# Cross attention: order of a turn on TensorE and ScalarE, and the tile loop written out

### What does this kernel compute?

```python
kvx = jnp.einsum('bsi,oi->bso', cond, w_kv_x)          # cond: (16, 1601, 256)
kx, vx = jnp.split(kvx, 2, axis=-1)
kx = _ln(kx.reshape(b, sc, g, d), kxln_w, kxln_b)
vx = vx.reshape(b, sc, g, d)
scores = jnp.einsum('bsghd,btgd->bghst', qx, kx) / np.sqrt(d)
p = jax.nn.softmax(scores, axis=-1)
xout = jnp.einsum('bghst,btgd->bsghd', p, vx).reshape(b, s, nh * d)
```

### What was edited?

Three things change in `cross_attend`. In TensorE's list `oa -1` comes ahead of `m 3`, and the first piece of this turn's product, `pv 0 0`, moves from behind `m 6` to a place between `m 4` and `tr 3`; the other pieces of that product move up with it, so that `pv 0 2` stands ahead of `tr 6` instead of behind it. In ScalarE's list `raw 4` moves behind `tr 2` and `oa -1`. VectorE's list stays. And on all five engines the loop over tiles 1 to 6 becomes straight code, with the tile number a constant.

```diff
         ORDER = [("sc", 0), ("m", 0), ("oa", -2), ("tr", 0), ("m", 1), ("pv", -1, 0), ("ob", -2), ("pv", -1, 1),
-                 ("sc", 1), ("pv", -1, 2), ("pv", -1, 3), ("m", 2), ("tr", 1), ("m", 3), ("oa", -1), ("tr", 2), ("m", 4),
-                 ("tr", 3), ("m", 5), ("ob", -1), ("tr", 4), ("m", 6), ("pv", 0, 0), ("tr", 5), ("pv", 0, 1), ("tr", 6),
-                 ("pv", 0, 2), ("qb",), ("pv", 0, 3)]
+                 ("sc", 1), ("pv", -1, 2), ("pv", -1, 3), ("m", 2), ("tr", 1), ("oa", -1), ("m", 3), ("tr", 2), ("m", 4),
+                 ("pv", 0, 0), ("tr", 3), ("m", 5), ("ob", -1), ("tr", 4), ("m", 6), ("pv", 0, 1), ("tr", 5), ("pv", 0, 2),
+                 ("tr", 6), ("qb",), ("pv", 0, 3)]
         ACT_ORDER = [("raw", 0), ("sq", 0), ("oa", -2), ("exp", 0), ("tr", 0), ("raw", 1), ("sq", 1), ("raw", 2), ("tr", 1),
-                     ("raw", 3), ("exp", 1), ("raw", 4), ("tr", 2), ("oa", -1), ("sq", 2), ("tr", 3), ("sq", 3),
+                     ("raw", 3), ("exp", 1), ("tr", 2), ("oa", -1), ("raw", 4), ("sq", 2), ("tr", 3), ("sq", 3),
                      ("raw", 5), ("sq", 4), ("tr", 4), ("raw", 6), ("sq", 5), ("sq", 6), ("tr", 5), ("tr", 6), ("qb",)]
...
-            tile(0)
-            with pe.Fori(1, TILES - 1) as t:
+            for t in range(TILES):
                 tile(t)
-            tile(TILES - 1)
```

More of the change, by code:

```diff
@@ L951, in tile @@
                             load_rows(b + 2, jj)
-            tile(0)
-            with sp.Fori(1, TILES - 1) as t:
+            for t in range(TILES):
                 tile(t)
-            tile(TILES - 1)
             store(TILES - 1)
@@ L1024, in tile @@
                             convert_piece(jj, slot, b + 1, n)
-            tile(0)
-            with gp.Fori(1, TILES - 1) as t:
+            for t in range(TILES):
                 tile(t)
-            tile(TILES - 1)
         @block.scalar
@@ L1120, in tile @@
                         part(t, j, o)
-            tile(0)
-            with act.Fori(1, TILES - 1) as t:
+            for t in range(TILES):
                 tile(t)
-            tile(TILES - 1)
             for o in (("oa", -2), ("oa", -1)):
@@ L1398, in tile @@
                         part(t, j, o)
-            tile(0)
-            with v.Fori(1, TILES - 1) as t:
+            for t in range(TILES):
                 tile(t)
-            tile(TILES - 1)
             for o in (("on", -2), ("oa", -2), ("ob", -2), ("on", -1), ("oa", -1), ("ob", -1)):
```

### What did one profiled run look like?

One profiled execution on the slowest core, in us unless ns is written; L12 is line 12 of the kernel. 1 busy time (PEld: TensorE's weight loads), 2 busy tenths in 40 slices (PEclk: granted clock), 3 DMA queues, 4 the chain that ended last, 5 costly groups with the idle time before them and its releaser, 6 DMA issues. The chain is left out here.

```text
span 2936.3 us, 51489 instructions
## 1 busy us (share of the span) xinstructions
PE 2280.6 (78%) x17490; PEld 1745.2 (59%) x17490; DVE 2048.6 (70%) x4338; ACT 1274.2 (43%) x2258; POOL 1367.0 (47%) x773
## 2 busy tenths in 40 slices
PE   2466553898989889889988988988999885657665
PEld 0244342677777677767767767776777764535442
DVE  8888874767777577766756767677677773756665
ACT  4545541555455455545545545454555542011111
POOL 2466563556656456565655646656556552000000
PEclk8778765999999999999999999999999997778876
DMA  2010113435444354453544535345354325310100
GB/s 101 15 44 21 43 43 111 87 72 112 79 100 101 60 119 83 89 101 66 112 73 98 109 60 119 78 94 101 66 112 76 80 54 136 122 36 1 36 4 4
DMA packets 593337, 221.60 MB, mean 75 GB/s; under 512 B 546288, under 2 KB 580544, under 8 KB 591936
## 3 DMA queue, kind: packets, MB, share of 16 engines
q1 hardware_dynamic: 593088, 218.38, 34.7%
HBM read 64.18 MB, written 17.83 MB: 28 GB/s over the span
## 5 line engine op out<-in xcount | busy, mean ns | idle before, releaser
L71 PE MATMUL x_kc<-x_wk,x_ctxT 128*128 128x256 f16 x4992 | 679.3, 289 | 64.0 <-DVE x_wv L1265 37.7
L71 PE MATMUL x_ox<-x_ctxp,x_pt 128*128 128x256 f16 x4992 | 614.3, 274 | 0.7 <-DMA x_pt<-x_ph 0.7
L71 PEld LDWEIGHTS x_kc<-x_wk,x_ctxT 128*128 128x128 f16 x4992 | 494.5, 103 | 188.9 <-ACT x_kraw L1056 71.5
L1056 ACT ACTIVATE x_kraw<-x_kc 128x512 f32<-128x512 f32 (+1 forms) x448 | 254.0, 567 | 703.4 <-PE x_kc L71 696.7
L1314 DVE SCALAR_TENSOR_TENSOR x_kT<-x_tp,x_hv,x_kT 128x512 f16<-128x512 f32 (+1 forms) x448 | 317.8, 709 | 326.2 <-ACT x_kT L1075 325.3
L71 PEld LDWEIGHTS x_ox<-x_ctxp,x_pt 128*128 128x128 f16 x4992 | 482.5, 98 | 55.3 <-issue 0.9
L990 POOL TENSOR_TENSOR x_kn<-x_kraw,x_rk 128x2304 f32<-128x2304 f32 x64 | 311.7, 4870 | 391.1 <-DVE x_rk L1297 391.1
L1005 POOL TENSOR_TENSOR x_ph<-x_pb,x_ph 128x1601 f16<-128x1601 f32 x128 | 414.7, 3240 | 23.8 <-POOL x_ph L1002 23.8
L1156 PE MATMUL x_tp<-x_ident,x_kn 128*128 128x128 f32 x1664 | 275.5, 287 | 155.7 <-DVE x_onT L1350 147.3
L1002 POOL TENSOR_SCALAR x_ph<-x_pb 128x1601 f16<-128x1601 f32 x128 | 196.4, 1534 | 423.1 <-ACT x_pb L1102 423.1
L1075 ACT ACTIVATE x_kT<-x_tp,x_hv 128x512 f16<-128x512 f32 (+1 forms) x448 | 292.8, 653 | 176.5 <-PE x_tp L1156 176.3
(11 more groups left out here) (214 smaller groups left out, 2825.4 us busy)
## 6 DMA issues: line engine op xcount, KB each, us to landing
x_stage<-in_ctx SPq DMA_DIRECT2D x16, 896.0 KB, 5.8
x_stage<-in_ctx SPq DMA_DIRECT2D x16, 640.0 KB
scr_q<-a_qxT SPq DMA_DIRECT2D x8, 1024.0 KB, 3.9
x_qs<-scr_q SPq DMA_DIRECT2D x16, 512.0 KB, 4.6
scr_core<-a_catc SPq DMA_DIRECT2D x8, 512.0 KB, 2.6
x_pt<-x_ph SPq DMA_TRANSPOSE x256, 3.8
scr_x<-x_catx SPq DMA_DIRECT2D x8, 512.0 KB, 3.3
f_cat<-scr_core SPq DMA_DIRECT2D x8, 512.0 KB, 5.6
```

The costliest lines, as they stand in the source:

```text
L71: last = pe.matmul(out, lhs[i], rhs[j], start=start and n == 0, stop=stop and n == len(parts) - 1)
L1056: act.activation(kraw[:, 4 * i:4 * i + n // P, :].rearrange("p n d -> p (n d)"), kc[:, 0:n], ACT.Copy).then_inc(kraw_ready, 1)
```

### How long did it take before?

| what | value |
|---|---|
| time, median of 3 runs | 2932.82 us |
| profiled execution: its own time | 2938.19 us |
| profiled execution: span | 2936.3 us |
| mean granted TensorE clock | 0.885 |
| PE, DVE, ACT, POOL busy over the span | 2280.6, 2048.6, 1274.2, 1367.0 us |
| in the 300 us from 1200 to 1500: PE, DVE, ACT, POOL busy | 263.93, 204.55, 150.15, 165.60 us |
| in the same 300 us: granted clock, DMA share | 0.95, 0.45 |

### Did it help?

Change in run time: -3.8%.

The kernel after takes 2816.86 us (median of 4 runs, 2811.42 to 2824.52) against 2930.51 us for the kernel before beside it: a ratio of 0.9615, 95% interval 0.9581 to 0.9649, or 113 us less (103 to 123). The forecast was 2750 us with a range of 2685 to 2850.

The account below looks back on a forecast made before the run. TensorE was taken to bound the cross attention; 2933 us less 155 (2.5 us net over about 62 turns) less 30 (five loop returns) gave about 2750 us, 8 times in 10 between 2685 and 2850.

Parts of the forecast that it names:

- The pause and what shortens it: TensorE's wait ahead of the fourth key transpose: 2.38 us less 1.3 (product piece) and 0.5 (ScalarE copy) leaves 0.6 us idle.
- The clock: Behind TensorE's pause in each turn: so short a pause leaves the clock up, which returns another 1.3 us.
- The step that failed: In the cross attention: TensorE bounds it, so filling its pause and keeping its clock up saves 3.1 us a turn.
- 0.6 us given back: VectorE's unchanged list: key-norm chain and normalising come closer to the end, delaying the next turn's first output transpose and maximum.
- The length of a turn: In the cross attention: TensorE's large wait comes 53 times in 1600 us, so a turn lasts about 30.2 us.
- The 155 us forecast for the lists: Reordered lists in the cross attention: net 2.5 us a turn over about 62 turns, 155 us.
- The loop: The tile loop's five returns: stop and slower scores cost about 6.5 us each; straight code saves 30 us.
- The way to the other side: Early product piece stops TensorE 1 to 2 us longer, straight-code fetches stop engines: about 3000 us; slower by over 0.3%, 0.06.

### Why was the prediction right in direction and range, with a gain of 183 us forecast and 113 measured?

The main cause of the measured outcome: TensorE's pause of 2.38 us a turn, ahead of the fourth key transpose, was shortened enough that the granted clock no longer fell behind it, and the five loop returns went. With straight code alone the kernel took 2908.5 us; with straight code and ScalarE's copy of the raw keys moved behind the output's evacuation, nothing else, 2818.6 us; with straight code and only the product pieces moved, 2830.6; the full change took 2816.9. The clock over 600 to 2200 us went from 0.96 to 1.00 between the first two, and a tile of eight turns from about 239 to 227.5 us. So each of the two ways to shorten the pause was enough alone, and together they bought hardly more.

Point by point:

- **The pause and what shortens it.** The forecast put the pause at 2.38 - 1.3 (a product piece in it) - 0.5 (the earlier evacuation) = 0.6 us; it measured 0.48. Both terms were about right: with the copy on ScalarE moved alone the pause was 1.79, with the piece in it alone 1.07.
- **The clock.** The forecast gave 1.3 us for every turn. A turn with the clock down is up to 1.5 us longer (30.15 against 28.63), but behind the same pause the clock was down in only part of the turns: in 33 of 56 without a return in the kernel before, and in 45 of 61 with straight code and the old lists, which makes about 45 x 1.5 / 61 = 1.1 us a turn. This is most of what the lists gained on straight code, 1.5 us a turn (29.9 to 28.4); the turns at full clock gave the other 0.4.
- **The step that failed: TensorE's idle time is not what a turn is made of.** The forecast started from "TensorE bounds the cross attention" and counted the filled pause as time, less 0.6 us given back. Of the 1.9 us taken from the pause, 1.2 came back in small waits: TensorE's waits without the loop's were (126.3 + 13.6 + 0.9) / 53 = 2.66 us a turn before and 111.5 / 56 = 1.99 after; the pause fell from 2.38 to 0.48, so the rest rose from 0.3 to 1.5. In place of the 1.2 us forecast (1.3 + 0.5 - 0.6), the shorter pause itself was worth about 0.5 us a turn, the difference between turns at full clock. Taking the product piece out of the pause again cost 11 us where 80 us of idle time came back (2827.5 us), and kernels with pauses of 1.8, 1.1 and 0.5 us differed by 14 us in no order.
- **The length of a turn.** The forecast read 30.2 us from 53 waits in 1600 us, which counts the time of the loop's returns in. The turns without a return took 28.6 to 30.8 us (the first, 27.6), 29.7 on average.
- **Where it went.** For the 0.6 us that it took back the forecast named the keys' root and normalising at the end of VectorE's list, and was half right. The path runs from the root to GpSimd's normalising (5.05 us), which holds up VectorE's 128 by 1 add behind the maximum until it ends, and so the exponential and the output's split of the next turn. Two Newton steps for three gave 33 us (2784.3); the add and its neighbour as operations with a scalar operand gave 44 (2772.9). No run has both, so whether they add up is open. The 155 us forecast for the lists were about 90 (2908.5 to 2816.9), so 65 are missing, and of the time of a turn 44 us could still be had at this one pair of small instructions. About 0.2 us a turn, 12 us in all, is the clock's term (1.3 forecast, 1.1 measured); how the rest divides is not shown.
- **The loop.** Forecast 30 us, measured 20 (ratio 0.9930, interval 0.9906 to 0.9954) with the old lists and about 23 with the new. The stop and the half clock behind it were put at 6.5 us a return; the five turns that held one took 187.7 us and the same five in straight code 150.7, so 7.4 us each were saved, 37 in all. With the old lists about 14 of these were lost again, since without returns the clock was down in more of the other turns (in 42 of 56 instead of 33).
- **The way to the other side** was the product piece arriving before its transposed probabilities. It happened, and was small: TensorE waited for them 8 times in 1600 us, 6.7 us in all.

### What carries over to other kernels?

A pause on the busiest engine is worth its length only if no other path is nearly as long. Before counting it, look at turns that differ in one thing (here the clock) and follow the path of the next-longest wait through every engine. Here a copy moved on an engine that was 43% busy was worth as much as the whole reordering, because it kept TensorE's clock up. On VectorE, write a small operation with a per-partition vector as a scalar operand and not as a second tensor where GpSimd works on SBUF tensors beside it; here that gave 44 us.

### What did the runs show of the hardware?

- A VectorE add on 128 by 1 elements with two tensors in SBUF took 0.16 us when GpSimd was idle. When it started while GpSimd's normalising, on two SBUF tensors, was under way, it ended 0.01 to 0.02 us after that one, in all 58 such cases in the kernel before and in all 63 in the kernel after, where it took 1.25 to 1.70 us. With the second input as a scalar it took 0.21 us in all 128 uses. The reverse shows too: GpSimd's normalising took 5.05 us where VectorE's 1.22 us normalising had started 0.06 us ahead, and 4.04 us where GpSimd had started first; then VectorE's took 2.04 us. The two rows, at a loop return of the kernel before:

```profile
1248.86 4.04 POOL L990 TENSOR_TENSOR x_kn<-x_kraw,x_rk 128x2304 f32<-128x2304 f32 x1 [7.58 <-DVE x_rk L1297]
1251.93 2.04 DVE L1305 TENSOR_TENSOR x_kn<-x_kraw,x_rk 128x1024 f32<-128x1024 f32 x1 [3.19 <-issue]
```

  GpSimd ends at 1252.90, and VectorE 1.07 us later. The Trainium skill, page "SBUF — State Buffer", section "Who interferes with whom", says that a VectorE instruction with two SBUF inputs contends with a GpSimd instruction that reads SBUF, that whichever starts first keeps the shared ports for its whole length, and that a VectorE instruction with at most one SBUF input, outside the modes that use two ports, does not contend. These runs agree: the add waited for GpSimd's end, the engine that started second was the one that became longer, and the add with a scalar operand took 0.21 us beside GpSimd as well.
- A pause of 2.38 us on TensorE was followed by half clock in some turns (0.94 over the turn, a projection of 1.48 us taking 2.77) and not in others: the clock was down in 33 of 56 turns without a return in the kernel before and in 45 of 61 with straight code. Behind pauses of 1.79, 1.78 and 1.07 us it never fell: each of the three kernels has 1.00 over 1600 us. Half clock made a turn 1.2 to 1.5 us longer.
- A return of the loop stopped TensorE for 4.0 to 4.5 us and left it at half clock for most or all of the scores behind it (3.5 to 4.2 us instead of 2.20). Straight code of eight tiles showed no stop at any tile's end.
